# A DLRM tower on one core: row order of the pair features, order of the first id loads, place of one layer-2 half

**Trace summary.** The page is one execution under the profiler, slowest core; times in us unless marked ns, Lnnn a source line. Parts: engine busy times, 40 slices in busy tenths (PEclk is TensorE's granted clock), DMA queues, the critical chain, the costliest instruction groups (busy, mean ns, idle before and its releaser), DMA issues.

```text
span 358.0 us, 10391 instructions
## 1 busy us (share of the span) xinstructions
PE 325.9 (91%) x4192; PEld 312.3 (87%) x4192; DVE 240.7 (67%) x721; ACT 183.7 (51%) x360; POOL 250.0 (70%) x264
## 2 busy tenths in 40 slices
PE   0558789999999999999999999999999999999576
PEld 0548679989999998999899999999899999998565
DVE  3889987996469762995389654986299556951012
ACT  1345555556633763457534664557445664366224
POOL 5777777777777777777777777777777777775020
PEclk9987999999999999999999999999999999999989
DMA  5999657664447434662457444653356344421230
GB/s 146 235 249 246 157 160 193 158 168 133 99 101 181 115 76 103 139 170 69 99 120 187 95 82 106 149 149 69 103 131 185 82 98 102 125 68 46 34 78 0
DMA packets 48069, 44.80 MB, mean 125 GB/s; under 512 B 26790, under 2 KB 42150, under 8 KB 48022
## 3 DMA queue, kind: packets, MB, share of 16 engines
q1 hardware_dynamic: 38448, 26.89, 31.8%
q0 software_dynamic: 8320, 16.87, 19.5%
q10 hardware_dynamic: 1254, 0.39, 0.6%
HBM read 39.33 MB, written 4.78 MB: 123 GB/s over the span
## 4 chain that ended last, share of the span: by engine, by line
PE 81%; DVE 7%; DMA 6%; SPq 2%; ACT 2%; issue 1%; POOL 0%; ACTq 0%
PE ps_o L335 39%; PE ps_m L386 16%; PE ps_g L375 15%; PE ps_t L346 7%; DVE onehot L749 5%; DMA oh_ids<-onehot_ids 3%; DVE tbl_lo L734 2%; DMA interaction_scratch<-inter 2%; PE ps_m L416 2%; SPq L207 1%; DMA x<-interaction_scratch 1%; PE ps_g L446 1%; POOL interaction_scratch L190 0%; SPq L228 0%; ACT emb L555 0%
## 5 line engine op out<-in xcount | busy, mean ns | idle before, releaser
L313 POOL DMA_INDIRECT rows<-tables,idx x256 | 247.4, 966 | 80.4 <-issue 76.9
L749 DVE TENSOR_SCALAR onehot<-oh_ids,rownum 125x256 fp32r<-125x256 int32 x640 | 200.2, 388 | 50.9 <-PE ps_o L335 43.1
L335 PE MATMUL ps_o<-onehot,tbl_hi 125*128 125x256 f32 x640 | 163.9, 295 | 22.0 <-DVE tbl_lo L734 21.8
L335 PE MATMUL ps_o<-onehot,tbl_lo 125*128 125x256 f32 x640 | 159.0, 287 | 0.0
L335 PEld LDWEIGHTS ps_o<-onehot,tbl_hi 125*128 125x128 f32 x640 | 125.0, 195 | 27.3 <-DVE tbl_lo L734 23.3
L335 PEld LDWEIGHTS ps_o<-onehot,tbl_lo 125*128 125x128 f32 x640 | 125.4, 196 | 0.0
L555 ACT ACTIVATE emb<-ps_o 128x256 f32<-128x256 f32 x80 | 49.3, 740 | 87.0 <-PE ps_o L335 87.0
L375 PEld LDWEIGHTS ps_g<-emb 128*54 128x54 f32 x2048 | 53.6, 130 | 4.8 <-issue 1.8
L375 PE MATMUL ps_g<-emb 128*54 128x54 f32 x2048 | 56.0, 214 | 1.8 <-ACT emb L581 0.8
L571 ACT ACTIVATE emb<-ps_t 128x512 f32<-128x512 f32 x63 | 45.8, 729 | 9.9 <-PE ps_t L346 9.6
L595 ACT ACTIVATE inter<-ps_g 128x432 f32<-128x432 f32 x64 | 33.9, 532 | 15.6 <-PE ps_g L375 13.1
(11 more groups left out here) (60 smaller groups left out, 206.5 us busy)
## 6 DMA issues: line engine op xcount, KB each, us to landing
oh_ids<-onehot_ids SPq DMA_DIRECT2D x80, 128.0 KB
rows<-tables,idx POOLq DMA_INDIRECT x256, 2.4
x<-interaction_scratch SPq DMA_DIRECT2D x23, 117.0 KB
inter<-small_tables SPq DMA_DIRECT2D x4, 448.0 KB
interaction_scratch<-inter SPq DMA_DIRECT2D x30, 47.2 KB
x<-small_tables SPq DMA_DIRECT2D x3, 448.0 KB
h<-small_tables SPq DMA_DIRECT2D x3, 448.0 KB
interaction_scratch<-inter SPq DMA_DIRECT2D x32, 38.2 KB
```

Of the source, the lines that this page charges most:

```text
L313: pool.indirect_dma_start(rows[e][:, k, :], None, tables[k], bass.IndirectOffsetOnAxis(ap=idx[:, NG * hh + k:NG * hh + k + 1], axis=0),).t ...
L335: mm = pe.matmul(o, tbl[p][:, k, c, :], onehot[n % SLOTS_OH][:, c, :], start=(c + p == 0), stop=(c == TCHUNKS - 1 and p == 1))
L749: op = nc.vector.tensor_scalar(onehot[n % SLOTS_OH][:, c, :], oh_ids[0:TPART, n % IDS, :], rownum[:, c:c + 1], None, ALU.is_equal)
```

**Timings so far.**

| what | value |
|---|---|
| time, median of 3 runs (range) | 359.95 us (359.73 to 360.1) |
| profiled execution, its own time / span | 359.83 us / 358.0 us |
| TensorE busy | 325.9 us (91%) |
| VectorE / ScalarE busy | 240.7 us (67%) / 183.7 us (51%) |
| GpSimd busy: 256 gathers (L313) | 247.4 us, mean 966 ns, idle before them 80.4 us, 76.9 of it issue |
| a gather from issue to landing, two of the last (median) | 2.4 us |
| one half of layer 2 on the chain (12 matmuls, L386) | 1.43 us |
| last load of `x` on the chain (345.77 us) | 2.71 us |

**Reference program.**

```python
e = jnp.stack([tbl_0[ids[:, 0]], ..., tbl_25[ids[:, 25]]], axis=1)        # 2048 x 26 x 128
combined = jnp.concatenate([dense_features[:, None, :], e], axis=1)       # 27 features
interactions = jnp.einsum('bfd,bgd->bfg', combined, combined)
iu, ju = jnp.triu_indices(27, k=1)
z = jnp.concatenate([dense_features, interactions[:, iu, ju]], axis=1)    # 128 + 351
h = jnp.concatenate([z, dense_features], axis=1)
h = jnp.maximum(h @ W_top1 + b_top1, 0.0)                                 # 607 -> 512
h = jnp.maximum(h @ W_top2 + b_top2, 0.0)                                 # 512 -> 256
y = h @ W_top3                                                            # 256 -> 1
```

**Patch.** In each chunk of `x` and in the rows of the weights `w1_pairs` that go with it, the 117 rows stand by feature first and shift second, where they stood by shift first and feature second. The queue of SyncE issues the ids of lookups 2 and 3 ahead of the second table and of the third and fourth. In the last body, the first half of layer 2 of block 6 stands behind the grams of the last half.

```diff
@@ load_x
             src = bass.AP(tensor=scratch.tensor, offset=(PAIR_F * c * (WRAP + 1) + 1) * BLOCK,
-                          ap=[[BLOCK, SHIFTS], [(WRAP + 1) * BLOCK, PAIR_F], [1, BLOCK]])
+                          ap=[[(WRAP + 1) * BLOCK, PAIR_F], [BLOCK, SHIFTS], [1, BLOCK]])
             eng.dma_start(x[0:PAIR_ROWS, c, :], src).then_inc(x_loaded[c], 16)
@@ the queue of SyncE
             load_ids(0)
             load_stage(sp, 0)
             load_ids(1)
+            load_ids(2)
             load_stage(sp, 1)
-            load_ids(2)
+            load_ids(3)
             sp.dma_start(ident[:, :], identity).then_inc(ident_loaded, 16)
             load_stage(sp, 2)
             load_stage(sp, 3)
-            load_ids(3)
             load_dense(0)
@@ last_body of TensorE
                 transposes(b, 2)
-                layer2(m, 0)
                 last_transposes()
                 grams(b)
+                layer2(m, 0)
                 layer2(m, 1)
                 layer3(m)
@@ kernel, on the host
     pairs = [row_of[tuple(sorted((SLOTS[f], SLOTS[(f + k) % FEATURES])))]
-             for c in range(PAIR_CHUNKS) for k in range(1, SHIFTS + 1)
-             for f in range(PAIR_F * c, PAIR_F * (c + 1))]
+             for c in range(PAIR_CHUNKS) for f in range(PAIR_F * c, PAIR_F * (c + 1))
+             for k in range(1, SHIFTS + 1)]
```

**Outcome.** Run time went down by 0.6%.

The changed kernel takes 357.63 us (median of 5, 356.9 to 357.75) against 359.95 us before (median of 5 on the same footing, 359.41 to 360.25): ratio 0.994, interval 0.9926 to 0.9954. That is 2.3 us faster by the medians, 2.2 us by the ratio; forecast were 359.2 us and 0.75 us.

The account below looks back on a forecast made before the run. The prediction took TensorE to set the pace through the middle, with GpSimd's untouched gathers beside it limiting the last transposes. Sum: 359.95 - 1.0 (earlier grams) + 0.2 (loads of x) = 359.15, say 359.2 us; range 358.5 to 360.8 us.

Parts of the forecast that it names:

- the gathers bound the last body: In the last body, the last gather, landing at about 329.7 us, holds the last transpose; grams start about 1.0 us earlier.
- the early ids would be swallowed by the gathers: At the start, VectorE's 2.73 us wait shrinks, passing 2 to 2.7 us to TensorE, unusable because the last gather lands late.
- the loads of x cost 0.2 us: At the loads of x, 9 long runs spread less evenly over DMA engines: 0.2 us more on the last load's 2.71 us.
- everything behind them moves with them: Behind the last grams, all that follows comes earlier with them, by about 1.0 us.
- a danger ahead of the last grams: TensorE idles most of 4 us there, its clock halves, costing 1.7 us in the grams: about 360.8 us; slower overall 0.24.

**Why the time fell three times as far as forecast.**

**The main cause is the half of layer 2 alone.** Moving its 12 matmuls behind the last grams, with nothing else changed, gave ratio 0.9941, 2.1 us, against 0.994 for the whole change. It does two things of like size: it lets the last grams start earlier (the half left out altogether: 1.15 us faster by the ratio), and it puts work into TensorE's wait for the last stores, which ScalarE issues ahead of the values that TensorE needs next (the half left where it was and computed once more in the wait: 0.90 us faster by the ratio, with more work). By the medians these are 0.73 and 0.66 us. The forecast had 1.0 us for the first, nothing for the second, and 0.2 us against them for the loads of x. With the work in the wait TensorE's clock stood at its lower level of 1.2 GHz for less time: by the mean granted clock of all timed executions, an estimated 5.1 us where the half was computed twice, against 9.2 us before and 9.5 us with the half left out. That the clock is how this share comes about is what profiles and clocks bear out; no run held the clock alone.

**That the gathers bound the last body: right.** The last transpose waited 0.53 us for the last gather in the changed kernel, and the last grams started 3.40 us behind that gather's issue, 4.40 us before. The forecast had 1.0 us for this step, and leaving the half out measured 1.15 us (0.6 to 1.65 us by its interval). Over all profiles the step was 3.98 to 4.40 us with the half ahead of the grams and 3.38 to 3.51 us without. That it came out at the forecast 3.40 us in the changed kernel owes something to luck, as two small misses cancel: the transpose started 2.59 us after the gather's issue where 2.46 was forecast, and from its start to the grams 0.28 us was saved where 0.15 was forecast.

**That the early ids would be swallowed by the gathers: right.** VectorE's wait of 2.73 us was gone, and TensorE's first grams started about 2 us earlier in all three profiles with the early ids (48.1 to 49.0 us) than in the five without (50.0 to 51.4 us). By the last grams but one that lead was down to 0.5 us by the means, with a scatter of 1.8 us (323.6 to 325.4 us against 323.9 to 325.8 us), and with the early ids alone the time was 0.9995 of before (0.9976 to 1.0014). In the three profiles TensorE had waited 0.7 to 2.7 us for gathered rows on the way; without the early ids it waited 1.2 us in one profile, 0.6 us in another and not at all in three. That the string of gathers came 0.83 us earlier in the changed kernel's profile is no gain of the ids: over all profiles its last issue lies anywhere from 326.1 to 328.7 us, with the ids in either order.

**That the loads of x cost 0.2 us: not seen in the time.** From the last load's issue to the copy that waits for it there were 2.83 and 2.87 us in the two profiles with the new rows, 2.66 to 2.74 us in the six with the old ones, so about 0.1 us of the sort that was forecast; the new rows alone took 0.9995 of before (0.9972 to 1.0018). The loads did spread over fewer engines by the packets: each of the 24 loads has 4 fewer (38,448 to 38,356 on SyncE's queue for 23 loads, 1,254 to 1,250 on ScalarE's for one). The Trainium skill, DMA: Bandwidth & Descriptors, section "Why a DMA increments its semaphore by 16 and not by 1", says that such a load runs on the largest number of engines up to 16 that divides the slowest dimension of both sides, and that each of these engines posts one increment: 13 engines for the old pattern and 9 for the new. The trace agrees, by the 4 packets, if each increment is one of them.

**The step that failed: "everything behind them moves with them".** By this the forecast meant that all that follows the last grams comes 1.0 us earlier and is otherwise unchanged. It put the half of layer 2 into TensorE's wait for the stores and counted it there as nothing: no cost, as TensorE waits there anyway, and no gain. The work in the wait measured 0.90 us of gain. TensorE was idle for 4.50 us in that wait in the kernel before, its clock fell to 1.2 GHz 0.24 us after it had work again, and the last block's layers run behind it. In the profile of before this happened to cost nothing; in that of the new row order of x alone the half clock lasted 6.8 us, and layer 1 took 0.85 us instead of 0.48 us for four matmuls on the critical chain; with the half left out, layer 2 of the last block ran at half pace. With 1.43 us more work in the wait the clock was at half level for 3.4 us in the three profiles with the half moved, and not at all in the one with the half computed twice. The end of the span, from the copy of the last chunk of x, took 9.5 to 9.6 us in these four and 9.5 to 11.0 us in the four others.

The clock was in the forecast only as a danger ahead of the last grams, where TensorE was to idle most of 4 us. It stayed at 2.4 GHz there: in the changed kernel TensorE had waited 0.7 us for gathered rows earlier, and idled 0.53 us before the last transpose and 0.51 us behind it. The Trainium skill, TensorE: Matmul & The Clock Gate, section "HAM oscillation — how this bites in real kernels", tells that waits for data let the gate throttle TensorE so that the next stretch starts cold, and advises to arrange the work so that it stays warm. The traces agree with the first in seven of eight profiles, where the clock fell between 1.1 us before and 0.6 us after the first matmul behind the wait; with the second the 0.90 us agrees.

What stays open: the means of the two groups of four stretches differ by 0.6 us, much of it from the 11.0 us, which are from the slowest of the executions with the half left out; the timed gain of the busy wait is 0.90 us (0.4 to 1.4 us by its interval). Whether the rest is anything but scatter wasn't tried. The instant at which the last store landed moved by up to 1.15 us between profiles (2.53 to 3.68 us from its issue to the next load), with no order by the parts of the change.

**What to carry to other kernels.**

Work that is moved into a wait isn't free of effect there: here TensorE idled some 4.5 us with its own matmuls behind the wait, and putting 1.43 us of work into it gained about as much (0.90 us) as taking that work off the path (1.15 us). Where two engines are near a tie, sum up only what is left behind the slower one's last event: the 2 us that TensorE won from the ids were worth nothing, since GpSimd's string of gathers ended no sooner. And before a difference between two profiles is put down to a change, see whether the same step moves in profiles without it.

**What was not expected of the hardware.**

A gather's issue on GpSimd takes about 0.94 us nearly always (under 0.96 us for 225 to 232 of the 256 in each profile), but two to five in each profile take 1.29 to 1.96 us. Some recur: all five profiles with the old order of the ids have one of 1.96 us at 44.1 to 45.5 us, one of 1.33 to 1.36 us at 52.6 to 54.0 us and one of 1.53 to 1.95 us at 63.4 to 64.9 us. The one that took 1.75 us before began at 12.12 us, while the tables were being loaded, and took 1.04 to 1.76 us in these five. All 256 issues sum to 246.2 us in the profile where the string ended first (last issue at 326.12 us) and to 248.7 us in the one where it ended last (328.69 us), a difference a little larger than what this change is worth. TensorE's clock can fall a second time after it has come back: in the kernel with the half left out it was at half level from 340.4 to 343.8 us and again from 350.6 to 354.0 us, the second time after a stretch in which TensorE was busy 1.70 of 2.00 us by the records. Where the half was computed twice, stretches with 1.33 to 1.78 of 2.00 us busy were followed by no fall.
